# A two-layer graph network on one core: the sorted edge list is turned in two free PSUM banks at the norm's end, z statistics and table loads are placed elsewhere

## The chip, the core and the metric

One core of a Trainium2 chip runs the whole kernel. The metric is the device time of one execution in microseconds; the median of three runs before the change is 4383.87 us (4382.24 to 4384.48). One further execution was profiled, and all rows below come from it. The engines are called PE (TensorE), DVE (VectorE), ACT (ScalarE), POOL (GpSimd) and SP (SyncE).

## The reference

There are 12,500 nodes with 256 features and 212,500 edges sorted by target. The first layer sums the neighbours' rows, adds (1 + eps) of the own row, applies two dense layers, normalizes over the nodes (mean and variance of each feature), adds rows of x and normalizes each row. The second layer sums the rows of that result, each times its edge's weight, applies one dense layer and a ReLU, adds its input and normalizes each row again.

```python
agg = jax.ops.segment_sum(h[src], dst, num_segments=N)
z = (1.0 + eps_gin) * h + agg
z = jax.nn.relu(z @ W1 + b1) @ W2 + b2
z = (z - jnp.mean(z, axis=0)) * jax.lax.rsqrt(jnp.var(z, axis=0) + BN_EPS) * gamma + beta
x = _layernorm(x + z + h)                                        # h is x
gathered = edge_val[:, None] * x[edge_col]
support = jax.ops.segment_sum(gathered, edge_row, num_segments=N_NODES)
out = _layernorm(x + jax.nn.relu(support @ weight))
```

## The kernel before

**Three stages.** The first sum runs over 98 tiles of 128 target nodes. POOL gathers the source rows of 128 edges with one indirect DMA (L552) into a ring of 32 rows, each of two such columns, 830 rows in all, some 8.5 a tile; a quarter of the ring is eight rows. SP waits for each quarter's landing and passes it on (L456 to L463). DVE makes one-hot tiles that say which edge belongs to which of the tile's nodes (`ones_of_tile`, L891 to L920, the comparisons at L899). PE multiplies one-hots and gathered rows into one of two PSUM banks (`sum_tile`, groups at L1283, the row shared with the tile before at L1293, the own row at L1266). ACT copies the sum out (`summed`, L1598 to L1604). Then follow, one to three pairs of tiles later, the turn and two dense layers; ACT evacuates their result z into `z_pair`, which has two halves (`z_out`, L1616 to L1625), and stores it to DRAM (`keep_z`). DVE takes the statistics of each half (`z_stats`, L922 to L927). ACT may fill a half again only when the statistics of two pairs earlier are done.

**A sort beside it.** During the first sum DVE also sorts the edges into 49 buckets of 256 nodes for the second sum, in 47 blocks of 18 edge rows, one block to a pair of tiles. In a block `members` counts (L763 to L802), `places` finds each edge's place (L804 to L862), `take` copies them, and `keyed` (L875 to L889) builds with slot_is (L881), of_run (L884) and values (L887), six times a block, the operands with which PE packs the edges into runs (`pack`, L1361). ACT stages each block's runs to DRAM (`keep_runs`, `stage`). The order on DVE is written out by hand in `block` (L1019 to L1031): members, half of the block before's keyed, one-hots of the odd tile, the other half, one z statistic, places, take, one-hots of the next even tile. Each one-hot call first loads ten numbers of the tile from a table in SBUF into registers (`entry`, L377 to L382, recorded at L379); `entry2` (L384 to L389, recorded at L386) loads six for the second sum.

**The tail.** After the last block DVE finishes the last one-hots, computes where each run goes in the sorted list (`bucket_regions`, `run_targets`, L971 and L975) and which chunks of the list belong to which bucket (`chunk_rows`, L1008 to L1013), raises `s_targets`, and takes the statistics that are left. SP, once all 47 blocks are staged, reads all runs back with two DMAs (L500, L501) and then loads the norm's first groups (L477, L481). POOL puts the 47 runs into the sorted list in DRAM one after the other by indirect DMA (L590) and gathers the list back in 14 blocks of rows (L607).

**The norm.** When all z statistics are there, 25 groups of four tiles (the last of two) are scaled, turned on PE into half 0 or 1 of PSUM (`turn_group`, L1442 to L1452; banks 0 to 3 or 4 to 7), added to x and normalized on DVE and ACT, and stored to `x1_dram`.

**The list's turn.** Then the gathered list is made ready. A list entry is a pair: a key (256 times the row to gather, plus the place of the summing node in its bucket) and a weight.

```python
dve.wait_ge(s_rows2, 16 * BLOCKS)
for some in (slice(0, 4), slice(4, BLOCKS)):
    setup(nc.vector.tensor_copy(key_i[:, some, :], rows2[:, some, :, 0]))
...
for of in (from_f, into_f, None):
    for b0 in range(0, BLOCKS, 4):
...
act.wait_ge(s_list2, N_LIST2)
act.dma_start(w3s, w3.rearrange("(k p) n -> p k n", p=P)).then_inc(s_w3, 16)
```

DVE splits the keys in SBUF (L1136 to L1145), PE turns three lists (sources, places, weights) in 12 PSUM banks' worth of 128x128 blocks (`turn_lists`, L1462 to L1476), ACT copies each bank out (`lists_out`, L1765 to L1773) and then loads the last weight matrix w3. PE waits for w3 (L1480) before it opens the second sum; the count that PE raises at its opening (L1556) releases POOL's gathers.

**The second sum.** 49 buckets of two tiles: POOL gathers rows of `x1_dram` (L618), DVE makes weighted one-hots (L1154), PE multiplies (L1493), and the dense layer, ReLU and last norm follow for each bucket.

Of the kernel before, what the change touches and what calls it, by code (L numbers as in the profile page):

```python
# [6 lines left out]
P = 128  # L7
D = 256
KH = D // P
WIDE = D + 16  # L10
PAIR = 2 * P
RING = 32
# [42 lines left out]
def gnn(nc, x, src, dst, edge_weight, w1, b1, w2, b2, gamma, beta, eps_gin, w3, lists, stage_dram, z_dram, x1_dram, out):  # L55
# [29 lines left out]
    with ctx:  # L85
# [156 lines left out]
        KEYS_AT = AHEAD * 2 * WIDE  # L242
        assert 2 * BLOCKS * P <= AHEAD * 2 * WIDE and RING * 2 <= 4 * P
        key_i = ring_f[:, KEYS_AT:KEYS_AT + BLOCKS * P].bitcast(i32).rearrange("p (b n) -> p b n", n=P)
        key_hi = ring_f[:, KEYS_AT + BLOCKS * P:KEYS_AT + 2 * BLOCKS * P].bitcast(i32).rearrange("p (b n) -> p b n", n=P)
        from_f = ring_f[:, KEYS_AT + BLOCKS * P:KEYS_AT + 2 * BLOCKS * P].rearrange("p (b n) -> p b n", n=P)
        into_f = ring_f[:, KEYS_AT:KEYS_AT + BLOCKS * P].rearrange("p (b n) -> p b n", n=P)
# [98 lines left out]
        s_targets = sem("s_targets")  # L346
        s_run = [sem(f"s_run{h}") for h in range(2)]
        s_rows2 = sem("s_rows2")
        s_keys = sem("s_keys")
# [42 lines left out]
        N_LIST2 = 3 * N_INDICES  # L392

# [10 lines left out]
        NEW, HEAD, M4, M2, END, LOW, REP, SHARED, OFF, SWEEP = range(10)  # L404
# [6 lines left out]
        def _(sp):  # L411
# [108 lines left out]
            sp.wait_ge(s_list2, 1)  # L520
            for h in range(2):
                load_idx2(0, h)
            sp.wait_ge(s_list2, N_LIST2)
# [14 lines left out]
        def _(pool):  # L538
# [66 lines left out]
            pool.wait_ge(s_run[1], 16 * (NS - FORE))  # L605
            for b in range(BLOCKS):
# [31 lines left out]
        def _(dve):  # L638
# [236 lines left out]
            def keyed(k, parts):  # L875

                for q in parts:
# [1002 lines left out]
```

## Time and profile before

| what | value |
|---|---|
| median of three runs | 4383.87 us |
| profiled execution, its time | 4377.4 us |
| its span, first to last instruction | 4374.5 us |
| PE, DVE, POOL, ACT busy, share of the span | 78, 60, 73, 9% |
| mean granted clock of PE | 0.903 of full speed |
| first sum, norm, second sum, rough starts | 93, 2187, 2329 us |

Times in rows count from the start of the span. A busy share is an average over stages with different limits, so the rows further down look at one stage or one moment each.

### The profile page before, as it was taken

To read this page: it belongs to the slowest core of one execution; us is meant where nothing else is said; L and a number is where in the kernel's file an instruction comes from. 1 tells how busy PE (TensorE), PEld (TensorE's weight loads), DVE (VectorE), ACT (ScalarE), POOL (GpSimd) and SP (SyncE) were. 2 spreads that over 40 slices of the span, in tenths; PEclk is the share of its full clock that TensorE was granted. 3 is DMA by queue.
4 is the path that set the end of the run, shared out by engine and by line. 5 is a ranking of instruction groups with operands and counts; after the bars stand their busy time and mean duration, and the time that the engine had idled before them with its cause. 6 is when DMAs were issued, how large, how long until landed. Compare 5 with 4: busy or idle time off the path is not lost.

```text
span 4374.5 us, 69588 instructions
## 1 busy us (share of the span) xinstructions
PE 3432.7 (78%) x16131; PEld 2823.7 (65%) x16132; DVE 2605.9 (60%) x5746; ACT 411.9 (9%) x1055; POOL 3195.1 (73%) x3456
## 2 busy tenths in 40 slices
PE   2788787877778787877636888888888888888887
PEld 2666676766666676766435666676666666666666
DVE  3888787877878787877474344344344344343343
ACT  0000000000000000000151000000000000000001
POOL 6777777777777777777345777777777777777775
PEclk7888888888888898889758999999999999999998
DMA  5344444444444444444583344434434344434343
GB/s 146 112 123 116 121 118 118 118 119 120 116 121 116 121 115 121 118 119 119 161 292 111 113 115 120 119 115 120 120 115 120 117 118 119 120 114 120 114 120 99
DMA packets 305380, 540.19 MB, mean 123 GB/s; under 512 B 85290, under 2 KB 197790, under 8 KB 305326
## 3 DMA queue, kind: packets, MB, share of 16 engines
q0 software_dynamic: 159424, 434.52, 34.5%
q10 hardware_dynamic: 89348, 67.77, 5.0%
q1 hardware_dynamic: 56554, 37.24, 2.9%
q8 instruction: 26, 0.43, 0.0%
q14 instruction: 28, 0.23, 0.0%
HBM read 489.80 MB, written 46.88 MB: 123 GB/s over the span
## 4 chain that ended last, share of the span: by engine, by line
POOL 34%; issue 27%; DVE 24%; DVEq 6%; PE 3%; DMA 2%; ACT 1%; POOLq 1%; ACTq 1%; SPq 0%; PEldq 0%
POOL ring L618 32%; DVE work L887 5%; DVEq L379 5%; DVE slot_is L881 3%; DVE work L784 2%; DVE ps L809 2%; DVE place_f L813 2%; POOL ring L552 1%; PE ps L1493 1%; DVE ones_sb L899 1%; DVE work L884 1%; DMA x_dram<-ring 1%; PE ps L1283 1%; DMA ring<-x_dram,idx 1%; DVE zstats L926 1%
## 5 line engine op out<-in xcount | busy, mean ns | idle before, releaser
L552 POOL DMA_INDIRECT ring<-in_x,idx x1664 | 1586.4, 953 | 503.7 <-issue 473.3
L618 POOL DMA_INDIRECT ring<-x_dram,idx x1612 | 1524.1, 945 | 521.0 <-issue 489.5
L1493 PE MATMUL ps<-ring,work 128*128 x6448 | 1527.1, 392 | 334.3 <-SPq L528 332.1
L1493 PEld LDWEIGHTS ps<-ring,work 128*128 128x128 f32 x6448 | 1221.7, 194 | 625.0 <-issue 465.6
L1154 DVE TENSOR_SCALAR work<-ps,dstT,wT 128x256 f32<-128x256 f32 x1612 | 741.8, 534 | 1136.0 <-PE ps L1493 1065.7
L1283 PE MATMUL ps<-ring,ones_sb 128*128 x3324 | 899.2, 418 | 133.4 <-DVE ones_sb L899 71.4
L1283 PEld LDWEIGHTS ps<-ring,ones_sb 128*128 128x128 f32 x3324 | 676.2, 210 | 286.1 <-issue 186.3
L899 DVE SCALAR_TENSOR_TENSOR ones_sb<-ps,tile_base,dstT 128x256 f32<-128x256 f32 (+1 forms) x294 | 316.1, 1103 | 219.2 <-issue 205.7
L1366 PEld LDWEIGHTS ps<-work 128*128 128x128 f32 x3384 | 414.6, 191 | 14.6 <-DVE work L887 2.3
L1366 PE MATMUL ps<-work 128*128 128x128 f32 x3384 | 415.8, 274 | 1.4 <-DVE work L887 1.4
L1293 PE MATMUL ps<-ring,ones_sb 128*128 x384 | 152.7, 536 | 233.8 <-DVE ones_sb L899 217.5
L884 DVE TENSOR_TENSOR work<-ps,current 128x768 f32<-128x768 f32 x282 | 266.6, 946 | 0.0
L887 DVE TENSOR_TENSOR work<-slot_is,ps 128x768 f32<-128x768 f32 x282 | 265.6, 942 | 0.0
L1293 PEld LDWEIGHTS ps<-ring,ones_sb 128*128 128x128 f32 x384 | 88.0, 254 | 264.1 <-issue 252.5
L1623 ACT ACTIVATE z_pair<-ps,cols 128x256 f32 (+1 forms) x98 | 41.2, 471 | 1496.6 <-DVE zstats L926 1451.9
L1784 ACT ACTIVATE work<-ps 128x512 f32<-128x512 f32 x49 | 29.3, 597 | 1446.9 <-PE ps L1523 1446.9
L881 DVE TENSOR_TENSOR slot_is<-ps,current 128x384 f32<-128x384 f32 x282 | 154.8, 549 | 6.7
L590 POOL DMA_INDIRECT lists<-work,target x47 | 45.5, 967 | 113.2 <-DMA lists<-work,target 71.9
L809 DVE TENSOR_TENSOR ps<-ps,work 128x588 f32<-128x588 f32 x141 | 109.7, 778 | 21.4 <-DVE place_f L813 0.5
L813 DVE TENSOR_REDUCE place_f<-ps 128x12 f32<-128x588 f32 x141 | 108.7, 771 | 20.6
L1346 PE MATMUL ps<-hidT,w2s 128*128 128x256 f32 x392 | 115.5, 424 | 3.8 <-ACT hidT L1613 3.8
L1450 PE MATMUL ps<-ident,ones_sb 128*128 128x128 f32 x196 | 48.0, 426 | 83.8 <-DVE ones_sb L1077 68.9
(244 smaller groups left out, 2160.2 us busy)
## 6 DMA issues: line engine op xcount, KB each, us to landing
ring<-in_x,idx POOLq DMA_INDIRECT x1664
ring<-x_dram,idx POOLq DMA_INDIRECT x1612, 2.7
z_dram<-z_pair ACTq DMA_DIRECT2D x49, 256.0 KB, 3.1
ones_sb<-x_dram ACTq DMA_DIRECT2D x49, 256.0 KB
ring<-z_dram SPq DMA_DIRECT2D x24, 512.0 KB, 6.0
ring<-in_x SPq DMA_DIRECT2D x24, 512.0 KB, 7.0
x_dram<-ring ACTq DMA_DIRECT2D x24, 512.0 KB, 4.3
out<-ones_sb ACTq DMA_DIRECT2D x48, 256.0 KB
```

The lines of the kernel that those rows point to most:

```text
L379: _, values = nc.values_load_multi_w_load_instructions(table[0:1, ds(j, 1), :].rearrange("a t f -> a (t f)"), engines=[eng.engine], min_va ...
L552: nc.gpsimd.indirect_dma_start(out=ring[:, q, c, :], out_offset=None, in_=x, in_offset=bass.IndirectOffsetOnAxis(ap=idx[:, q, c:c + 1], ax ...
L618: nc.gpsimd.indirect_dma_start(out=ring[:, q, c, :], out_offset=None, in_=x1_dram, in_offset=bass.IndirectOffsetOnAxis(ap=idx[:, q, c:c + ...
L881: nc.vector.tensor_tensor(slot_is[:, q % 2, :, :], p_iota[:, 0:SLOTS].unsqueeze(1).to_broadcast([P, WIDTH, SLOTS]), current[:, 1, mine].un ...
L884: nc.vector.tensor_tensor(of_run[:, q, :, :], p_iota.unsqueeze(1).to_broadcast([P, WIDTH, P]), current[:, 0, mine].unsqueeze(2).to_broadca ...
L887: nc.vector.tensor_tensor(values[:, q, :, :, :], slot_is[:, q % 2, :, :].unsqueeze(3).to_broadcast([P, WIDTH, SLOTS, 2]), p_packed[:, :, m ...
L899: return nc.vector.scalar_tensor_tensor(out=to.rearrange("p b c n -> p (b c) n"), in0=p_iota.unsqueeze(1).to_broadcast([P, 2 * n, P]), sca ...
L1154: last = nc.vector.tensor_scalar(to[:, b, c, :], bucket_nodes, dstT[:, ds(at + b, 1), c], wT[:, ds(at + b, 1), c], ALU.is_equal, ALU.mult)
L1283: last = nc.tensor.matmul(wide, ones_of[:, b, c, :], summands[:, ds((p + b) & (RING - 1), 1), c, :].rearrange("p a d -> p (a d)"), start=F ...
L1293: nc.tensor.matmul(wide, shared_of[bank][:, 0, c, :], summands[:, ds((new + (RING - 1)) & (RING - 1), 1), c, :].rearrange("p a d -> p (a d)"),
L1366: last = nc.tensor.matmul(p_pack, of_run[:, q, c, :], values[:, q, c, :, :].rearrange("p n f -> p (n f)"), start=(q == 0 and c == 0), stop ...
L1493: last = nc.tensor.matmul(to[:, t * D:(t + 1) * D], ones_of[:, b, c, t * P:(t + 1) * P], ring[:, ds((p + b) & (RING - 1), 1), c, :].rearra ...
```

## The change

- `entry` takes a slice of the table's columns. The columns are reordered so that DVE loads seven (SHARED to SWEEP) and PE nine (NEW to REP).
- On DVE the load for a tile is made inside `keyed`, between of_run and values of the last part before that tile's one-hots; `ones_of_tile` gets the values.
- The statistics of z pairs 42 to 45 stand in DVE's tail at single places; the rest follows behind `chunk_rows` as before.
- `s_targets` is raised at the end of `run_targets`; a new semaphore `s_chunks` stands at the end of `chunk_rows`, and POOL waits for it ahead of the row gathers, PE ahead of the second sum.
- The two read-back DMAs go from SP to ACT, between the tile pairs 47 and 48.
- The list is turned unsplit, keys first and then weights, in PSUM banks 2 and 3 alternately, on PE directly behind the norm's last `turn_group`. DVE unpacks the keys from PSUM behind the norm's last factors; ACT copies the weights only. POOL's wait for the list inside the second sum goes away, as the keys no longer lie in the ring.

```diff
-        def entry(eng, j):
+        def entry(eng, j, columns):
...
-                table[0:1, ds(j, 1), :].rearrange("a t f -> a (t f)"), engines=[eng.engine], min_val=0, max_val=MOST,
+                table[0:1, ds(j, 1), columns].rearrange("a t f -> a (t f)"), engines=[eng.engine], min_val=0, max_val=MOST,
...
-        NEW, HEAD, M4, M2, END, LOW, REP, SHARED, OFF, SWEEP = range(10)
+        SHARED, NEW, HEAD, M4, M2, OFF, SWEEP, END, LOW, REP = range(10)
...
-            sp.wait_ge(s_staged, 16 * NS)
-            sp.dma_start(all_runs[:, 0:FORE, :], stage_dram[0:FORE, :, :].rearrange("s p n -> p s n")).then_inc(s_back[0], 16)
-            sp.dma_start(all_runs[:, FORE:NS, :], stage_dram[FORE:NS, :, :].rearrange("s p n -> p s n")).then_inc(s_back[1], 16)
...
-            sp.wait_ge(s_list2, 1)
+            sp.wait_ge(s_keys2, 1)
...
+            pool.wait_ge(s_chunks, 1)
             for b in range(BLOCKS):
...
-                        if q == AHEAD:
-                            pool.wait_ge(s_list2, N_LIST2)
...
+                    if tile is not None and q == parts[-1]:
+                        found = entry(dve, tile, MAKES)
                     dve.wait_ge(s_slot_is, PARTS * k + q + 1)
...
-                setup(nc.vector.scalar_tensor_tensor(out=target[:, :], in0=target_f[:, :], scalar=run_offset[:, 0:1], in1=run_begin[:, :],
-                                                     op0=ALU.add, op1=ALU.add))
-                sync()
+                nc.vector.scalar_tensor_tensor(out=target[:, :], in0=target_f[:, :], scalar=run_offset[:, 0:1], in1=run_begin[:, :],
+                                               op0=ALU.add, op1=ALU.add).then_inc(s_targets, 1)
...
-                    keyed(k - 1, range(PARTS // 2))
-                ones_of_tile(2 * k + 1, 1)
+                    second = keyed(k - 1, range(PARTS // 2), 2 * k + 1)
+                else:
+                    second = entry(dve, 2 * k + 1, MAKES)
+                ones_of_tile(2 * k + 1, 1, second)
...
-            keyed(NS - 1, range(PARTS // 2))
-            ones_of_tile(2 * NS + 1, 1)
-            keyed(NS - 1, range(PARTS // 2, PARTS))
-            ones_of_tile(2 * NS + 2, 0)
-            ones_of_tile(2 * NS + 3, 1)
+            second = keyed(NS - 1, range(PARTS // 2), 2 * NS + 1)
+            ones_of_tile(2 * NS + 1, 1, second)
+            first = keyed(NS - 1, range(PARTS // 2, PARTS), 2 * NS + 2)
+            z_stats(NS - 5)
+            z_stats(NS - 4)
+            ones_of_tile(2 * NS + 2, 0, first)
+            z_stats(NS - 3)
+            ones_of_tile(2 * NS + 3, 1, entry(dve, 2 * NS + 3, MAKES))
             regions_and_targets()
+            z_stats(NS - 2)
             chunk_rows()
-            with dve.Fori(NS - 5, DUOS - 1) as m:
+            for m in range(NS - 1, DUOS - 1):
                 z_stats(m)
...
+            dve.wait_ge(s_followed, 1)
+            for n in range(N_INDICES):
+                size = min(4, BLOCKS - 4 * n) * P
+                mine = slice(4 * n * P, 4 * n * P + size)
+                dve.wait_ge(s_rows2T, n + 1)
+                setup(nc.vector.tensor_copy(key_i[:, 0:size], ps[:, 2 + n % 2, 0:size]))
                 sync()
+                setup(nc.vector.tensor_scalar(idx2[:, mine], key_i[:, 0:size], 8, None, ALU.arith_shift_right))
                 sync()
+                nc.vector.scalar_tensor_tensor(out=into2[:, mine], in0=idx2[:, mine], scalar=-float(BUCKET),
+                                               in1=ps[:, 2 + n % 2, 0:size], op0=ALU.mult, op1=ALU.add).then_inc(s_keys2, 1)
...
+            def turn_lists():
+
+                pe.wait_ge(s_rows2, 16 * BLOCKS)
+                for column in range(2):
+                    for m in range(N_INDICES):
+                        n = column * N_INDICES + m
+                        if 2 <= n < N_INDICES + 2:
+                            pe.wait_ge(s_keys2, n - 1)
+                        elif n >= N_INDICES + 2:
+                            pe.wait_ge(s_list2, n - 1 - N_INDICES)
+                        for b in range(4 * m, min(4 * m + 4, BLOCKS)):
+                            last = nc.tensor.transpose(ps[:, 2 + n % 2, (b - 4 * m) * P:(b - 4 * m + 1) * P],
+                                                       rows2[:, b, :, column], ident[:, :])
+                        last.then_inc(s_rows2T, 1)
+            turn_lists()
             pe.wait_ge(s_u, NT)
...
-            pe.wait_ge(s_targets, 1)
+            pe.wait_ge(s_chunks, 1)
...
             two_tiles(NS, 5, False)
+            act.wait_ge(s_staged, 16 * NS)
+            act.dma_start(all_runs[:, 0:FORE, :], stage_dram[0:FORE, :, :].rearrange("s p n -> p s n")).then_inc(s_back[0], 16)
+            act.dma_start(all_runs[:, FORE:NS, :], stage_dram[FORE:NS, :, :].rearrange("s p n -> p s n")).then_inc(s_back[1], 16)
             two_tiles(NS + 1, 5, False, False)
...
+            for m in range(N_INDICES):
+                n = N_INDICES + m
+                size = min(4, BLOCKS - 4 * m) * P
+                act.wait_ge(s_rows2T, n + 1)
+                nc.scalar.activation(w2T[:, 4 * m * P:4 * m * P + size], ps[:, 2 + n % 2, 0:size], ACT.Copy).then_inc(s_list2, 1)
+            act.wait_ge(s_list2, N_INDICES)
             act.dma_start(w3s, w3.rearrange("(k p) n -> p k n", p=P)).then_inc(s_w3, 16)
```

## Rows read from the trace of the kernel before

**Rows 1.** Waits of POOL (us in total, times, longest), and its gathers (duration min/median/max ns).
```profile
POOL ring L552 <- PE ps L1283: 12.1, 13, 8.4
...
L552 POOL DMA_INDIRECT ring<-in_x,idx x1664: 940/946/2718, 7.1 to 2115.4; - x185
```
**Rows 2.** Chain that ended last (start us, us, what): two blocks' member comparison, 36 blocks apart.
```profile
285.17 2.00 DVE work L784
...
1829.19 1.99 DVE work L784
```
**Rows 3.** Waits of PE for DVE's one-hots, as in rows 1.
```profile
PE ps L1293 <- DVE ones_sb L899: 217.5, 52, 6.0
...
PE ps L1283 <- DVE ones_sb L899: 71.4, 63, 2.1
```
**Rows 4.** Waits as in rows 1; then the timeline: start, us, instruction, [idle before <-releaser].
```profile
PE ps L1278 <- ACT agg L1604: 21.5, 1, 21.5
...
2136.64 0.47 ACT L1623 ACTIVATE z_pair<-ps,cols 128x256 f32<-128x256 f32 x1 [61.02 <-DVE zstats L926]
```
**Rows 5.** Timeline of PE in tile 97: its first group, and its last step.
```profile
2152.82 1.90 PE L1283 MATMUL ps<-ring,ones_sb 128*128 x8
...
2159.97 0.59 PE L1266 MATMUL ps<-x_pair,self_term 128*128 128x256 f32 x2
```
**Rows 6.** Timeline from the norm's end to the second sum's first gather.
```profile
2313.64 0.42 DVE L1138 CAST ring<-work 128x512 int32<-128x512 f32 x1
...
2325.47 0.38 ACTq L1776 DMA_DIRECT2D work<-in_w  x1
...
2329.10 0.94 POOL L618 DMA_INDIRECT ring<-x_dram,idx  x1 [30.29 <-PEq L1556]
```
**Rows 7.** Table loads on DVE's queue (duration min/median/max ns): ten columns, then six.
```profile
L379 DVEq TENSOR_LOAD <-table x98: 2264/2282/3019, 48.1 to 2102.9; - x98
...
L386 DVEq TENSOR_LOAD <-table x49: 1384/1389/1411, 2325.5 to 4301.3; - x49
```
**Rows 8.** Timeline of DVE in one block: last keyed part, odd and even one-hots.
```profile
1066.78 0.55 DVE L881 TENSOR_TENSOR slot_is<-ps,current 128x384 f32<-128x384 f32 x1
...
1068.11 0.94 DVE L887 TENSOR_TENSOR work<-slot_is,ps 128x768 f32<-128x768 f32 x1
1070.06 3.31 DVE L899 SCALAR_TENSOR_TENSOR ones_sb<-ps,tile_base,dstT 128x256 f32<-128x256 f32 x3 [1.01 <-issue]
...
1095.27 3.29 DVE L899 SCALAR_TENSOR_TENSOR ones_sb<-ps,tile_base,dstT 128x256 f32<-128x256 f32 x3 [3.08 <-issue]
```
**Rows 9.** Timeline of SP's queue: first issue behind the last quarter's landing.
```profile
2120.19 0.48 SPq L461 DMA_DIRECT2D idx<-srcT  x1
```
**Rows 10.** Timeline of PE in one block, behind a wait and later.
```profile
1096.09 2.08 PE L1293 MATMUL ps<-ring,ones_sb 128*128 x4 [5.64 <-DVE ones_sb L899]
1099.29 3.79 PE L1283 MATMUL ps<-ring,ones_sb 128*128 x8 [1.12 <-DVE ones_sb L899]
...
1120.58 1.90 PE L1283 MATMUL ps<-ring,ones_sb 128*128 x8
```
**Rows 11.** Timeline: second read-back DMA, first run put, first row gather.
```profile
2142.95 3.15 SPq L501 DMA_DIRECT2D work<-stage_dram  x1
...
2155.99 1.00 POOL L590 DMA_INDIRECT lists<-work,target  x1 [39.41 <-DMA work<-stage_dram]
...
2281.21 0.99 POOL L607 DMA_INDIRECT work<-lists,chunk_row_i  x1 [6.01 <-DMA lists<-work,target]
```
**Rows 12.** Waits of ACT for the norm's groups, as in rows 1.
```profile
ACT ones_sb L1738 <- SPq L497: 21.0, 7, 3.4
```
**Rows 13.** DVE's groups by form in the first sum: count | busy us, mean ns | idle before.
```profile
L899 DVE SCALAR_TENSOR_TENSOR ones_sb<-ps,tile_base,dstT 128x2048 f32<-128x2048 f32 x97 | 228.0, 2351 | 4.8
...
L899 DVE SCALAR_TENSOR_TENSOR ones_sb<-ps,tile_base,dstT 128x256 f32<-128x256 f32 x194 | 92.9, 479 | 211.6 <-issue 203.0 <-PE ps L1266 8.5
```
**Rows 14.** Busy time in a stretch of the first sum: engines, then granted clock, DMA share, GB/s.
```profile
1100.00:1300.00 200.00, 166.24 (x853) 140.23 (x852) 161.16 (x308) 16.54 (x52) 153.07 (x170) 0.89 0.41 118
```

More of the change, by code:

```diff
@@ L241, in gnn @@
         ring_f = ring_rows[:, :, :, :].rearrange("p a c d -> p (a c d)")
[L242 to L247, printed above, removed]
+        assert BLOCKS * 2 * P <= NS * 2 * SLOTS and NS * 2 * SLOTS + 4 * P <= 8704 and RING * 2 <= 4 * P and LG <= 2
+        key_i = work[:, NS * 2 * SLOTS:NS * 2 * SLOTS + 4 * P].bitcast(i32)
         idx2 = srcT[:, :, :].rearrange("p r c -> p (r c)")
@@ L346, in gnn @@
         s_targets = sem("s_targets")
+        s_chunks = sem("s_chunks")
         s_run = [sem(f"s_run{h}") for h in range(2)]
         s_rows2 = sem("s_rows2")
-        s_keys = sem("s_keys")
+        s_keys2 = sem("s_keys2")
         s_rows2T = sem("s_rows2T")
@@ L391, in gnn @@
         N_INDICES = -(-BLOCKS // 4)
-        N_LIST2 = 3 * N_INDICES
         def at_group(g, t):
@@ L873, in take, with keyed @@
                 stand(dve)
-            def keyed(k, parts):
+            def keyed(k, parts, tile=None):
+                found = None
                 for q in parts:
@@ L889, in keyed, with ones_of_tile @@
                                             ALU.mult).then_inc(s_values, 1)
-            def ones_of_tile(j, bank):
-                new, head, m4, m2, _, _, _, shared, off, sweep = entry(dve, j)
+                return found
+            MAKES = slice(SHARED, SWEEP + 1)
+            def ones_of_tile(j, bank, found):
+                shared, new, head, m4, m2, off, sweep = found
                 counted = sweep * RING + off
@@ L1012, in chunk_rows @@
                 sync()
-                nc.vector.tensor_copy(table2[0:1, :, M22], pairs_to[0:1, 0:NBK]).then_inc(s_targets, 1)
+                nc.vector.tensor_copy(table2[0:1, :, M22], pairs_to[0:1, 0:NBK]).then_inc(s_chunks, 1)
             def regions_and_targets():
@@ L1022, in block @@
                 if old >= 1:
-                    keyed(k - 1, range(PARTS // 2))
-                ones_of_tile(2 * k + 1, 1)
+                    second = keyed(k - 1, range(PARTS // 2), 2 * k + 1)
+                else:
+                    second = entry(dve, 2 * k + 1, MAKES)
+                ones_of_tile(2 * k + 1, 1, second)
                 if old >= 1:
-                    keyed(k - 1, range(PARTS // 2, PARTS))
+                    first = keyed(k - 1, range(PARTS // 2, PARTS), 2 * k + 2)
+                else:
+                    first = entry(dve, 2 * k + 2, MAKES)
                 if old >= 5:
@@ L1030, in block @@
                 take(k)
-                ones_of_tile(2 * k + 2, 0)
-            ones_of_tile(0, 0)
+                ones_of_tile(2 * k + 2, 0, first)
+            ones_of_tile(0, 0, entry(dve, 0, MAKES))
             for k in range(5):
@@ L1208, in _ @@
             nc.vector.tensor_copy(bucket_nodes, iota_f[:, :]).then_inc(s_bucket_nodes, 1)
-            dve.wait_ge(s_list2, N_LIST2)
+            dve.wait_ge(s_list2, N_INDICES)
+            dve.wait_ge(s_keys2, N_INDICES)
             dve.wait_ge(s_bucket_nodes, 1)
@@ L1269, in sum_tile @@
             def sum_tile(j, bank, others):
-                new, head, m4, m2, end, low, rep, _, off, sweep = entry(pe, j)
+                new, head, m4, m2, off, sweep, end, low, rep = entry(pe, j, slice(NEW, REP + 1))
                 first = sweep * RING
@@ L1762, in _ @@
             keep_x1(NG - 1, LG, 0)
-            def lists_out():
-                act.wait_ge(s_followed, 1)
-                n = 0
-                for to in (idx2, into2, w2T):
-                    for b0 in range(0, BLOCKS, 4):
-                        size = min(4, BLOCKS - b0) * P
-                        act.wait_ge(s_rows2T, n + 1)
-                        nc.scalar.activation(to[:, b0 * P:b0 * P + size], ps[:, n % 4, 0:size], ACT.Copy).then_inc(s_list2, 1)
-                        n += 1
-            lists_out()
-            act.wait_ge(s_list2, N_LIST2)
+            for m in range(N_INDICES):
[4 more added lines that the diff above has]
+            act.wait_ge(s_list2, N_INDICES)
             act.dma_start(w3s, w3.rearrange("(k p) n -> p k n", p=P)).then_inc(s_w3, 16)
```

26 lines of the change are left out of this document (1 added, 25 removed).

## The prediction, written before the changed kernel was run

> **What bounds the kernel now.** I read the stages first, then who waits for whom, then the order of time around the places the diff names. The first sum (to about 2116 us) and the second (from 2329 us) are two long, even stretches; between them lie 213 us of tail, norm and list building. In the first sum POOL issues 1664 gathers of 0.95 us, and hardly one waits: PE held it up 12.1 us in all, 8.4 of them once at the start, and the last gather starts at 2115.4 us [rows 1]. So POOL sets that stage's pace, about 42.7 us for the 17 rows of a block of two tiles, and nothing the change does to DVE or PE can end the gathers sooner. DVE has almost the same period: its blocks start 42.89 us apart (36 intervals) [rows 2]. PE waits for DVE's one-hot tiles in every block, 217.5 us in one row [rows 3], plus 71.4 us at another line; that is 6.1 us a block. So PE follows DVE, and DVE is just too slow to make up the head start that POOL had. When the gathers end, PE has two tiles (96 and 97) still to sum.
>
> Those two tiles then don't start. PE stands 21.5 us for ACT's copy of tile 94's sum; ACT stands 61 us at the z evacuation before it, because z_pair has two halves and the older half's statistics are late; DVE comes to them only after it has made the targets and chunk rows, so that ACT goes on at 2136.64 us [rows 4]. Tile 97 is summed at 2160.56 us [rows 5]. From there to the norm, and through the norm, one chain runs (z stores, statistics, 25 groups, the turn of the lists, the load of w3), and the second sum starts at 2329.10 us [rows 6]. What shortens this chain shortens the kernel; the second sum is POOL's gathers again and is not touched.
>
> **The change, part by part.**
>
> *z statistics sooner.* Statistics 42 and 43 now stand ahead of tile 96's one-hots, 44 behind them, 45 ahead of the chunk rows. ACT's evacuations 42 and 43 are long done by then, so the four instructions of 42 and 43 cost DVE 1.5 us where it waited for PE anyway. PE no longer stands: 21.5 us off the chain [rows 4]. Late next is either PE's own work or the last rows' landing. The instructions of each statistic are the same, only their place changes.
>
> *Narrower and earlier table loads.* A table load of ten columns takes DVE 2282 ns, one of six 1389 ns [rows 7], so 223 ns a column; seven columns cost 1.61 us. Now the load before the odd tile leaves DVE idle 1.01 us and the one before the even tile 3.08 us [rows 8]. Both loads move into the keyed part, behind the issue of of_run and ahead of values; slot_is and of_run are then still to run, 1.33 us from the start of the one to the start of values [rows 8]. So 1.61 us meets at least 1.33 us of cover: idle there is 0 to 0.3 us. At the even tile some 0.8 us (3.08 less 2.28) stays for the wait and the address. A block gets 2.6 to 3.3 us shorter, 39.6 to 40.3 us, under POOL's 42.7. PE's load of nine columns saves 0.2 us, hidden in its wait.
>
> During the first sum this gains nothing, as POOL sets the pace; but PE catches up. Lag to be made up: with the stall alone gone, tile 97 would end at 2160.56 - 21.5 = 2139.1 us. With no lag it ends when its rows have landed: SP acts on the last quarter at 2120.19 us [rows 9], and from the first group of tile 97 to its end PE takes 2160.56 - 2152.82 = 7.7 us [rows 5], so 2127.9 us. The lag is 11.2 us over 46 blocks, 0.24 us a block; 2.6 us are there. So tile 97 ends 32.6 us sooner.
>
> Against that stands PE's clock. After a wait of 5.64 us for one-hots, the second group of PE's work here took 3.79 us where the same eight matmuls take 1.90 us later in the block, twice as long: the lower level, 1.2 GHz, against 2.4 [rows 10]. A PE that waits for the last quarter starts tile 97 so. I take 1.9 us, between 0 and 3.8 us (two groups).
>
> *Read-back moved from SP to ACT, targets signalled before the chunk rows.* Two DMAs, the longer with 3.15 us of issue [rows 11], now stand on ACT's queue behind the staging of block 46; behind them on ACT are the z evacuation 45 and tile 96's copy. If PE has caught up, block 46 is staged some 20 us before the gathers end, so neither is late; without that cover it costs up to 6 us (the two issues and the landing). SP, which only waits for tile 97 next, loses nothing. The runs are then put from about 2117 us instead of 2155.99, so the 125.2 us they take until 2281.21 [rows 11] end near 2242, and the 14 row gathers are done about 20 us before the norm's last group: still hidden. But 3.0 MB now land beside POOL's last gathers. The trace shows such a thing at the start, where the edge lists (3.4 MB) load: the slowest gather of all, 2.72 us instead of 0.95 [rows 1], stands there, 1.8 us over. I take 2 us, one such gather; the bounds are 0 and 5 us, about three.
>
> In the norm, groups that arrive late cost ACT 21.0 us in 7 waits [rows 12]. Runs that end some 40 us sooner leave the last third of its loads alone: 0 to 4 us, I take 1, since the runs move only 64 KB in 2.7 us.
>
> *Lists turned at the norm's end.* Before: DVE starts on the keys at 2313.64, eight instructions, then 12 bank turns; the last copy ends at 2325.47 and only then is w3 asked for (2.72 us), which holds POOL's start through PE [rows 6]. After: the first two banks are turned while DVE finishes the norm (banks 2 and 3, as the last group of two tiles needs only 0 and 1). DVE then unpacks four pieces. For 512 columns the multiply-add costs what the one-hots' form does, which reads PSUM too: 0.479 us for 256 columns and 1.045 ns for each more, from the two rows, so 0.75 us [rows 13]. The copy costs 0.42 us if it runs as the SBUF row [rows 6], 0.75 if PSUM makes it as slow as that; the shift, in SBUF, 0.43. That is 1.6 to 1.9 us, three times, 1.1 for the half piece and 0.3 of gaps: 6.2 to 7.2 us, so until 2319.8 to 2320.8. Then two full weight banks and a half one follow at some 1 us each: 2322.8 to 2323.8 against 2325.47. Gain 1.7 to 2.7 us, I take 2.0; 0 and 2.7 are the ends for the range. The Trainium skill (VectorE: DVE Perf Modes, Why PSUM operands drop a tier) says that fp32 operands in PSUM lose the faster modes; no row here shows such a copy out of PSUM. By that rule the copies cost the upper end, the gain is 1.7 us and the sum 31.4. What is late next is w3 itself, still loaded behind the last copy.
>
> **Sum.** 32.6 - 1.9 - 2 + 1 + 2.0 = 31.7 us. The profiled execution took 4377.4 us, 2.9 more than its span, so 4345.7; the median of the runs, 4383.87, lies 6.5 above it, so **4352 us**.
>
> **Rivals.**
> *Only the stall goes.* DVE gets no faster in effect, because the hoisted load holds values back and PE's packing with it, or PE or ACT takes over at the same pace. For: DVE and POOL have the same period, so a quarter of a microsecond decides. Against: PE's 6.1 us of waiting a block. 21.5 + 2.0 = 23.5 us: 4360 us.
> *ACT takes the stall over.* It waits for the staging and issues the read-back just when tile 96's copy is due. 23.5 - 6 = 17.5 us: 4366 us. Against: the copy isn't needed before tile 96 ends.
> *Nothing is left*: the tail is bound by something the chain hides, say the z stores; within 9 us of before. The chain gives no sign of it.
> *Slower, by the clock.* A PE that has caught up waits for each quarter of eight rows, about twice a block, and starts each time at the low level. Now the granted clock is 0.89 with one such start a block [rows 14]. One start costs half of 2.08 and of 3.79 us, 2.9 us [rows 10]. Without waits PE needs 42.9 - 6.1 = 36.8 us a block, one slow start included; two more give 42.6, just under POOL's 42.7. It decides from three more on: 45.5 us, 2.8 us x 46 blocks = 129 us lost against 31.7 won, 4481 us. But PE then no longer waits, and with it the slow starts end. The Trainium skill (TensorE: Matmul & The Clock Gate, HAM oscillation) tells of a kernel whose every short burst between DMA waits ran at the low clock; by that rule each batch here would start low, which is this rival's case.
>
> **Numbers.** Forecast 0.62; only the stall 0.20; ACT 0.07; nothing 0.06; slower 0.05. The forecast's ends are 32.6 + 4 + 2.7 = 39.3 us (4345) and 32.6 - 3.8 - 5 = 23.8 us (4360); with the second case and 1 to 3 us between runs the range is 4343 to 4364. About 0.2%, 8.8 us, is what a measurement of this kernel can tell from no change; faster by more than that is 0.89 (the first three), within it 0.06, slower 0.05.
>
> **What the profile would show.** PE's 21.5 us wait for ACT's copy gone; seven-column loads of 1.6 us and idle before the even one-hots under 1 us; PE waiting for SP's landed rows in the first sum instead of for DVE; tile 97 ending near 2130 us; runs put from 2117 us; from the norm's last group to the second sum's start some 2 us less. Wrong would be: DVE blocks still at 42.9 us at the stage's end, tile 97 after 2139 us, gathers longer than 0.95 us about the read-back for more than 5 us in sum, or a first sum past 2125 us.

## The result, and the profile after

The changed kernel takes **4363.31 us** (median of 5 runs, 4360.7 to 4364.46) against 4383.87: ratio 0.9953 (95% interval 0.994 to 0.9966), 20.6 us less, where 31.7 were forecast. 4363 us lies just inside the range. Measured again, beside other runs of the kernel before, the ratio was 0.9949 (0.9935 to 0.9963), 22.4 us less.

The longest waits of PE in the changed kernel (engine line <- releaser: us in total, times, longest):

```profile
PE ps L1498 <- SPq L521: 339.8, 314, 5.4
PE ps L1290 <- SPq L454: 325.0, 58, 45.0
```

POOL's gathers in its groups by line (count | busy us, mean ns | idle before):

```profile
L545 POOL DMA_INDIRECT ring<-in_x,idx x1664 | 1593.4, 958 | 504.2 <-issue 473.3 <-PE ps L1290 12.3 <-DMA idx<-in_src 3.9
L612 POOL DMA_INDIRECT ring<-x_dram,idx x1612 | 1528.5, 948 | 551.3 <-issue 490.2 <-PEq L1561 60.1 <-PE ps L1498 0.9
```

The table loads of PE and of DVE (duration min/median/max ns, first and last start):

```profile
L376 PEldq TENSOR_LOAD <-table x98: 2149/2156/2337, 45.2 to 2130.3; - x98
L376 DVEq TENSOR_LOAD <-table x98: 1602/1609/2286, 49.2 to 2080.3; - x98
```

Against [rows 3], PE hardly waits for one-hots in the first sum any more (13.4 and 9.6 us at its two lines instead of 71.4 and 217.5) but for SP's word that rows have landed (L454): it has caught up with POOL. The loads of seven columns take 1.61 us, as worked out from [rows 7]. The chain that ended last shows the last gather with its landing (start us, us, what):

```profile
2122.68 4.59 DMA ring<-in_x,idx
```

PE's timeline shows the end of the first sum (start us, us, instruction, [idle before]):

```profile
2128.13 6.95 PE L1290 MATMUL ps<-ring,ones_sb 128*128 x20 [16.18 <-SPq L454]
2134.92 0.59 PE L1273 MATMUL ps<-x_pair,self_term 128*128 128x256 f32 x2
...
2135.65 1.13 PE L1300 MATMUL ps<-ring,ones_sb 128*128 x4
...
2143.77 0.59 PE L1273 MATMUL ps<-x_pair,self_term 128*128 128x256 f32 x2
```

The 21.5 us stall of [rows 4] is gone. But what waited 16.18 us for the last landing is not tile 97: it is the second half of tile 96 (x20), then the tile's own row at 2134.92, and only behind that tile 97. PE's granted clock is 0.50 from 2128 to 2131 us, its lower level of 1.2 GHz, and 1.00 again from 2135 us on. Tile 97 ends at 2144.36 us, 20.7 us behind the last gather (2123.63); before, it was 44.2 us ([rows 1, 5]).

The turn of the list, timeline from the norm's end to POOL's first gather of the second sum:

```profile
2298.06 0.69 DVE L1146 CAST work<-ps 128x512 int32<-128x512 f32 x1
...
2299.25 0.69 DVE L1150 SCALAR_TENSOR_TENSOR dstT<-srcT,ps 128x512 f32<-128x512 int32 x1
...
2307.61 0.39 ACTq L1779 DMA_DIRECT2D work<-in_w  x1
...
2311.56 0.95 POOL L612 DMA_INDIRECT ring<-x_dram,idx  x1 [60.15 <-PEq L1561]
```

It takes 13.5 us instead of 15.5 [rows 6], and the load of w3 still stands last.

One thing is seen only over all runs: the second sum's gathers, whose code nobody changed, average 945 or 946 ns in some profiled executions and 948 in others, of whatever kernel (its length 2043 to 2046 or 2049 to 2050 us). The first sum's follow in the main (952 to 955 ns, or 955 to 958). Times of single executions differ by an estimated 5 to 8 us for that alone, worked out from these lengths. The 6.5 us by which the median before lay above the profiled execution may be of this kind; the other executions left no trace to show it. So the parts below are read as lengths of stages in one profiled execution each, and times against runs of the kernel before that were measured beside them.

| kernel (profiled execution) | ns a gather, first / second sum | last gather ends | tile 97 ends, after it | norm's start to second sum's | second sum |
|---|---|---|---|---|---|
| before | 953 / 945 | 2116.4 | 44.2 | 142.2 | 2045.4 |
| before_again | 953 / 945 | 2115.8 | 46.6 | 141.0 | 2043.7 |
| after | 958 / 948 | 2123.6 | 20.7 | 140.7 | 2050.0 |
| after_again | 954 / 945 | 2117.4 | 21.1 | 141.7 | 2044.5 |
| z_only | 952 / 945 | 2114.6 | 22.5 | 140.8 | 2045.8 |
| loads_only | 956 / 948 | 2120.0 | 23.8 | 142.6 | 2048.8 |
| list_only | 956 / 948 | 2119.1 | 42.8 | 141.0 | 2050.2 |
| no_loads | 955 / 948 | 2119.3 | 20.3 | 139.0 | 2049.8 |
| no_hoist | 955 / 945 | 2117.8 | 21.1 | 142.1 | 2045.2 |
| no_back | 955 / 945 | 2118.7 | 20.3 | 139.0 | 2043.3 |
| fine | 954 / 945 | 2116.4 | 16.9 | 142.3 | 2043.5 |
| fine_no_loads | 954 / 945 | 2116.9 | 23.4 | 139.5 | 2043.6 |
| early_w3 | 954 / 946 | 2117.0 | 21.2 | 132.2 | 2045.5 |
| best | 954 / 945 | 2117.3 | 17.6 | 132.8 | 2045.2 |

The norm's start is ACT's first affine of a group, the second sum's start POOL's first gather in it.

### The profile page after: what moved, and what is told of

It is laid out like the page before. It is cut to its first block, busy times and chain, and to the rows that moved or that the text cites. A ratio compares the mean times of both kernels' runs of the same rounds, so it can differ in the third digit from the quotient of the medians.

```text
span 4361.6 us, 69515 instructions
## 1 busy us (share of the span) xinstructions
PE 3410.1 (78%) x16117; PEld 2809.4 (64%) x16118; DVE 2603.8 (60%) x5750; ACT 413.7 (9%) x1049; POOL 3205.9 (74%) x3456
## 4 chain that ended last, share of the span: by engine, by line
POOL 65%; issue 22%; PE 7%; DMA 3%; POOLq 1%; DVE 1%; ACT 1%; ACTq 0%; SPq 0%; DVEq 0%; PEldq 0%
POOL ring L612 32%; POOL ring L545 32%; PE ps L1290 3%; PE ps L1498 2%; DMA x_dram<-ring 1%; PE ps L1373 1%; DMA ring<-x_dram,idx 1%; POOLq L621 1%; DMA ring<-in_x,idx 1%; DMA z_dram<-z_pair 1%; ACT ring L1731 1%; POOL ring L558 0%; POOLq L622 0%; PE ps L1340 0%; POOLq L396 0%
## 5 line engine op out<-in xcount | busy, mean ns | idle before, releaser
L1290 PE MATMUL ps<-ring,ones_sb 128*128 x3324 | 913.5, 423 | 362.9 <-SPq L454 325.0
L1290 PEld LDWEIGHTS ps<-ring,ones_sb 128*128 128x128 f32 x3324 | 679.0, 211 | 513.4 <-issue 413.3
L1373 PEld LDWEIGHTS ps<-work 128*128 128x128 f32 x3384 | 429.3, 197 | 18.5 <-DVE work L882 3.7
L1373 PE MATMUL ps<-work 128*128 128x128 f32 x3384 | 427.9, 279 | 2.5 <-DVE work L882 2.5
L1300 PE MATMUL ps<-ring,ones_sb 128*128 x384 | 110.1, 410 | 43.7 <-issue 33.8
L810 DVE TENSOR_SCALAR runs_i<-ranks_f 128x50 int32<-128x50 f32 x47 | 10.5, 222 | 214.5 <-ACT ranks_f L1676 214.5
L801 DVE TENSOR_TENSOR ps<-ps,work 128x588 f32<-128x588 f32 x141 | 109.7, 778 | 20.7
L805 DVE TENSOR_REDUCE place_f<-ps 128x12 f32<-128x588 f32 x141 | 108.7, 771 | 20.6
L1340 PE MATMUL ps<-aggT,w1s 128*128 128x256 f32 x392 | 109.8, 407 | 0.0
L1538 PE MATMUL ps<-work 128*128 128x256 f32 x392 | 104.3, 391 | 6.8 <-DVE ones_sb L1191 6.6
L1300 PEld LDWEIGHTS ps<-ring,ones_sb 128*128 128x128 f32 x384 | 65.8, 191 | 67.7 <-issue 62.1
```

The lines of the kernel that those rows point to most:

```text
L1290: last = nc.tensor.matmul(wide, ones_of[:, b, c, :], summands[:, ds((p + b) & (RING - 1), 1), c, :].rearrange("p a d -> p (a d)"), start=F ...
L1300: nc.tensor.matmul(wide, shared_of[bank][:, 0, c, :], summands[:, ds((new + (RING - 1)) & (RING - 1), 1), c, :].rearrange("p a d -> p (a d)"),
L1340: last = nc.tensor.matmul(p_hid[:, f * 2 * P:(f + 1) * 2 * P], w1s[:, k, f * P:(f + 1) * P], aggT[:, k, :], start=(k == 0), stop=(k == KH ...
L1373: last = nc.tensor.matmul(p_pack, of_run[:, q, c, :], values[:, q, c, :, :].rearrange("p n f -> p (n f)"), start=(q == 0 and c == 0), stop ...
```

## The experiments

**One part alone, on the kernel before.** z_only moves the z statistics as the change does:

```diff
+            z_stats(NS - 5)
+            z_stats(NS - 4)
             ones_of_tile(2 * NS + 2, 0)
+            z_stats(NS - 3)
             ones_of_tile(2 * NS + 3, 1)
             regions_and_targets()
+            z_stats(NS - 2)
             chunk_rows()
-            with dve.Fori(NS - 5, DUOS - 1) as m:
+            for m in range(NS - 1, DUOS - 1):
                 z_stats(m)
```

> The kernel before with the z statistics sooner, and nothing else. Theory: PE's 21.5 us wait for ACT's copy goes, and PE, still behind DVE, sums tiles 96 and 97 without a stop: tile 97 ends 22.8 us after the last gather (2160.56 - 21.5 - 2116.36). That is 2 us more than the 20.8 us of the changed kernel, where PE had caught up but had to wait for the last rows. So 4383.9 - 21.5 = 4362 us (4360 to 4364): nearly the whole gain of the change. Rival, the stall moves to another wait: 4370 us or more, with a wait over 5 us on PE or ACT behind 2116 us. On the first sum, whose last gather ended 7.3 us later after the change than before it: if the change did that (a faster DVE and PE slow POOL's gathers), it ends here within 2 us of 2116.4 us, as PE's lag is unchanged; if it is a difference between executions, it may fall anywhere from 2114 to 2126 us.

4354.04 us against 4376.61 beside it, ratio 0.995 (0.9936 to 0.9963): 22.6 us less, all of the change's gain (the 4362 us expected count from 4383.87, as do the times expected of the next two). Tile 97 ended 22.5 us after the last gather (22.8 expected). Its timeline of PE, tile 96's second half and tile 97's end:

```profile
2123.34 4.50 PE L1287 MATMUL ps<-ring,ones_sb 128*128 x20
...
2136.53 0.59 PE L1270 MATMUL ps<-x_pair,self_term 128*128 128x256 f32 x2
```

The 20 matmuls have no wait ahead of them and take 4.50 us, not 6.95: a PE that lags comes to them without a pause, at a granted clock of 1.00. It comes later, though: 9.7 us after the last gather starts, where the changed kernel is there after 5.5.

loads_only takes the narrower table slices and the hoist alone:

```diff
-                new, head, m4, m2, _, _, _, shared, off, sweep = entry(dve, j)
+                shared, new, head, m4, m2, off, sweep = found
...
+                    if tile is not None and q == parts[-1]:
+                        found = entry(dve, tile, MAKES)
```

> The kernel before with the table loads narrower and hoisted, and nothing else. Theory: PE catches up with the gathers as in the changed kernel (PE's waits for DVE's one-hots fall from 217 us to under 30, waits for landed rows appear), but tile 96 still waits for statistics that stand behind the targets and the chunk rows. DVE ended these at about 2123.5 us in the changed kernel; ACT's evacuation, its copy and 23.9 us of PE's work (2136.64 to 2160.56 before) follow, so tile 97 ends near 2150 instead of 2160.6: about 4373.5 us (4370 to 4377). With 21.5 from the statistics alone the parts would then sum to 32, and the whole to 23: they buy the same time. Rival, the faster DVE and PE slow the gathers by 7.3 us as the two traces seem to say: 4380 us, with the last gather at 2123 us or later.

4356.11 us against 4376.61, ratio 0.9953 (0.9939 to 0.9966): 20.5 us less, twice what was expected, and again the whole gain. Its timeline says why. ACT's evacuation behind the statistics:

```profile
2119.16 0.47 ACT L1633 ACTIVATE z_pair<-ps,cols 128x256 f32<-128x256 f32 x1 [58.84 <-DVE zstats L932]
```

And PE behind ACT's copy, in the same view:

```profile
2120.48 0.37 PE L1288 MATMUL ps<-zeros 1*128 1x257 bf16 x1 [21.84 <-ACT agg L1614]
...
2143.20 0.59 PE L1276 MATMUL ps<-x_pair,self_term 128*128 128x256 f32 x2
```

PE did catch up (it waits for one-hots 20 us in all), and the stall is still there, 21.84 us long, but it ends at the last gather's end (2120.0). I had put the late statistics some 6 us later; the trace has them early enough that the stall lies almost wholly beside the wait for rows. So each part alone gains 20.5 to 22.6 us, and both together no more: they buy the same time.

list_only turns the list as the change does, with nothing else:

```diff
+                nc.vector.scalar_tensor_tensor(out=into2[:, mine], in0=idx2[:, mine], scalar=-float(BUCKET),
+                                               in1=ps[:, 2 + n % 2, 0:size], op0=ALU.mult, op1=ALU.add).then_inc(s_keys2, 1)
...
-            lists_out()
-            act.wait_ge(s_list2, N_LIST2)
+            act.wait_ge(s_list2, N_INDICES)
```

> The kernel before with the sorted list turned at the norm's end, and nothing else. Theory: from the first key instruction to POOL's first gather of the second sum 13.5 us instead of 15.4, and nothing else moves: 4382 us (4380.5 to 4383.2). Rival, the turn lies beside the load of w3 and gains nothing: 4383.9 us. Its first sum is that of before to the instruction, so its last gather tells how far 2116.4 us moves from execution to execution; if only the change moved it, within 2 us.

4373.98 us against 4376.61, ratio 0.9994 (0.9985 to 1.0003): 2.6 us, in line with 1.9 but not told from nothing by time alone. From the first key instruction to the first gather it took 13.55 us. Its second use was the gathers:

```profile
L547 POOL DMA_INDIRECT ring<-in_x,idx x1664 | 1590.0, 956 | 503.3 <-issue 472.7 <-PE ps L1278 12.1 <-DMA idx<-in_src 3.8
L613 POOL DMA_INDIRECT ring<-x_dram,idx x1612 | 1528.7, 948 | 521.4 <-issue 490.3 <-PEq L1548 30.3 <-PE ps L1485 0.9
```

With the first sum of before, it still gathers at 956 and 948 ns.

before_again is the kernel before, unchanged.

> The kernel before once more. If the 7.3 us by which the first sum ended later after the change are a difference between executions, the last gather of this one lies away from 2116.4 us, by about what its time lies above the 4377.4 us of the profiled execution; if they are the change's, it ends within 2 us of 2116.4 us.

```profile
L552 POOL DMA_INDIRECT ring<-in_x,idx x1664 | 1586.0, 953 | 503.6 <-issue 472.3 <-PE ps L1283 13.2 <-DMA idx<-in_src 3.8
L618 POOL DMA_INDIRECT ring<-x_dram,idx x1612 | 1523.9, 945 | 523.6 <-issue 490.7 <-PEq L1556 32.8
```

4376.19 us, its last gather at 2115.8: within 2 us of 2116.4, as was to be seen if the 7.3 us are the change's. But its time lies no higher than 4377.4 either, so the other case would have looked the same, and this run alone tells nothing. list_only speaks for the execution, and the next run does so more plainly.

**The change again, and without the loads.**

> The changed kernel once more, beside the three below. 20.6 us under the kernel before of the same call (18 to 23). Its gathers tell whether the longer first sum belongs to the change: the kernel before gave 953 ns a gather twice, the statistics alone 952, but the list's turn alone, whose first sum is that of before, 956. If the rate is the execution's, this one lies anywhere from 952 to 958 ns; if it is the table loads', again at 956 to 958.

4352.58 us against 4375.0. Its gathers took 954 and 945 ns and ended at 2117.4, 6.2 us sooner than in the first trace of the same kernel. The six kernels with a PE that has caught up and 945 or 946 ns in the second sum end their gathers at 2117.4 us on average, the four that lag at 2115.9: 1.5 us of the 7.3 may be the change's, most of the rest is the execution's.

no_loads is the change with ten-column loads ahead of the one-hots, the reverse of loads_only's diff.

> The changed kernel with the table loads as before (ten columns, ahead of the one-hots), the other three parts kept. Theory: PE lags behind the gathers again, which costs little: with the statistics alone tile 97 ended 22.5 us after the last gather, with all of the change 20.8 us. So 1.7 us more than the changed kernel in this call (0.5 to 3). My forecast's term for the same thing was 11.1 us. Rival, a PE that has caught up slows the gathers (958 against 953 ns, 7.3 us in the first sum): then this one is 3 to 6 us faster than the changed kernel, with its gathers at 952 or 953 ns.

4351.65 us, ratio 0.9941 (0.9927 to 0.9954): 0.9 us less than the changed kernel, within the spread (4345.71 to 4357.06). Tile 97 ended 20.3 us after the last gather, not later than with the loads. Neither the 1.7 us more that were expected nor the rival's 3 to 6 us less are there: with the statistics sooner, the loads are worth nothing that shows. The time alone would not carry that, since this kernel's norm was 2.6 us shorter for another reason (see the read-back).

no_hoist keeps the seven columns, but loads them ahead of the one-hots again:

```diff
-                    if tile is not None and q == parts[-1]:
-                        found = entry(dve, tile, MAKES)
...
-                return found
+                return entry(dve, tile, MAKES) if tile is not None else None
```

> The changed kernel with seven-column table loads that stand ahead of the one-hots again, not inside the keyed part: narrower alone. Theory: two loads a block at 0.67 us less make a DVE block 1.3 us shorter, five times the 0.24 us a block that PE needs to catch up, so PE has caught up by the end all the same: it waits for landed rows at the end as in the changed kernel, tile 97 ends 20.5 to 21.5 us after the last gather, and the time is within 1.5 us of 4352.6. Rival, only the hoist lets PE catch up: PE's waits for one-hots stay near 200 us and it does not wait for the last rows.

4349.69 us (4349.52 to 4354.9), ratio 0.994 (0.9927 to 0.9954). That is 1.4 us under the lower end expected, and its five times lie in two clusters 5 us apart, so the time tells little. (The profiled execution is in the upper cluster and gathers at 945 ns, so the gathers are not all that moves a time.) The waits of PE tell more:

```profile
PE ps L1288 <- SPq L454: 319.1, 55, 47.6
```

So narrower loads alone let PE catch up; the hoist was not needed for it.

**What stands behind the last landing.** fine lets PE sum tile 96's whole pairs of rows before it waits for the tile's last row:

```diff
                     if g == HEADS // 2:
-                        pe.wait_ge(s_landed, end + first)
+                        pe.wait_ge(s_landed, m2 + first)
                         stand(pe)
...
+                pe.wait_ge(s_landed, end + first)
+                stand(pe)
                 with pe.If(m2 < end):
                     add(m2, last_of[bank], 1)
```

> The changed kernel, but PE's second half of a tile waits only for its whole pairs of rows, and for the tile's last row by itself ahead of that row. Tile 96 has its pairs up to row 823, the last of the quarter before, and only its last row, 824, in the last quarter. Theory (what my forecast missed: PE has 16.3 us of work after the last landing, 6.95 of it the second half of tile 96): four of the five rows of that half are summed before the landing, and tile 97 ends some 4 us sooner (3 to 5.5; 15.3 to 17.8 us after the last gather instead of 20.8), so the whole is 4 us shorter than the changed kernel. Rival, that work isn't what sets the end (the clock stays at its low level longer, or the chain to the norm waits for something else): under 1.5 us.

4348.3 us, 4.3 less than the changed kernel beside it; tile 97 ends 16.9 us after the last gather instead of 21.1. PE's timeline:

```profile
2104.48 3.63 PE L1290 MATMUL ps<-ring,ones_sb 128*128 x16
2120.54 2.07 PE L1290 MATMUL ps<-ring,ones_sb 128*128 x4 [12.43 <-SPq L454]
2122.40 1.06 PE L1273 MATMUL ps<-x_pair,self_term 128*128 128x256 f32 x2
```

16 of the 20 matmuls now run ahead of the landing; the four behind it take 2.07 us, at a granted clock of 0.50, as long as the four behind a wait in [rows 10].

> The changed kernel with the finer wait, but with the table loads as before. Theory: the loads bought nothing only because PE, once it had caught up, had to stand for the last landing and then ran 6.95 us where a PE that lagged came 1 to 2 us late and ran the same 20 matmuls in 4.50 us. With the finer wait a PE that has caught up has only 12.3 us left behind the landing, and one that lags gains nothing from it: tile 97 ends 20 to 22.5 us after the last gather as without the finer wait, not 16.9, and the whole is 4 us slower than with both (2.5 to 5.5). Rival, the loads buy nothing here either: within 1.5 us of the 4348.3 us.

(The edit is fine's on no_loads.) Tile 97 ends 23.4 us after the last gather, 6.5 us later than in fine; 3.2 of them are only a PE that lagged more than in no_loads (20.3). The time is 4353.5 us against 4377.9, 24.4 us less than before where fine had 26.7. So by the stage the loads now buy time; by the whole only 2.3 us, and the intervals overlap (0.9931 to 0.9958, 0.9928 to 0.9955), since its norm is 2.7 us shorter than fine's. The next run bears on that.

**The read-back.** no_back issues it from SP behind its last rows, and lets the runs wait for the chunk rows:

```diff
-            act.wait_ge(s_staged, 16 * NS)
...
+            sp.wait_ge(s_staged, 16 * NS)
...
-            pool.wait_ge(s_targets, 1)
+            pool.wait_ge(s_chunks, 1)
```

> The changed kernel with the read-back issued by SP after its last rows, as before, and the runs put only when the chunk rows are made. Theory: this part buys and costs nothing: the runs start some 12 us later, the rows of the list are still all there before the norm's end, and the last gathers' length doesn't change: within 1.5 us of the changed kernel's 4352.6. Rival, my forecast's terms: 3.0 MB beside the last gathers cost 2 us and a norm less disturbed gains 1; then this one ends its gathers 2 us sooner, and its norm takes 1 us more.

4349.62 us, ratio 0.9935 (0.9922 to 0.9949), 28.3 us under the kernel before beside it, some 3 to 6 us better than the changed kernel (the intervals overlap). The gathers did not end sooner (2118.7), so the read-back cost them nothing that shows; but the norm was 2.7 us shorter, the opposite of the forecast's term. The timeline of the same groups of the norm in after_again (x1 stores on ACT's queue, the last row gather, the affine that came late):

```profile
2236.18 0.39 ACTq L1737 DMA_DIRECT2D x_dram<-ring  x1
...
2240.14 0.95 POOL L601 DMA_INDIRECT work<-lists,chunk_row_i  x1 [0.30 <-issue]
...
2242.70 0.81 ACT L1746 ACTIVATE ones_sb<-ring,shift,scale 128x512 f32 x1 [5.71 <-SPq L493]
...
2245.73 0.39 ACTq L1737 DMA_DIRECT2D x_dram<-ring  x1
```

And in no_back:

```profile
2236.33 0.39 ACTq L1736 DMA_DIRECT2D x_dram<-ring  x1
...
2240.45 0.81 ACT L1745 ACTIVATE ones_sb<-ring,shift,scale 128x512 f32 x1 [3.33 <-SPq L493]
...
2243.49 0.39 ACTq L1736 DMA_DIRECT2D x_dram<-ring  x1
```

From one store to the next 9.6 us against 7.2, just where after_again's 14 row gathers run (2223.8 to 2241.1), with the DMA engines at a share of 1.02 there against 0.92 here. Busy time of that stretch (PE, PEld, DVE, ACT, POOL, then granted clock, DMA share, GB/s), in after_again:

```profile
2223.00:2241.00 18.00, 5.89 (x24) 4.70 (x24) 13.80 (x54) 8.96 (x18) 13.28 (x14) 0.50 1.02 344
```

In no_back:

```profile
2223.00:2241.00 18.00, 5.90 (x24) 4.71 (x24) 13.80 (x54) 9.45 (x19) 6.70 (x7) 0.50 0.92 308
```

In after, after_again, fine and no_hoist the row gathers end near 2240 to 2251 us, and from the norm's start to the second sum's it is 141.7 us on average. In no_loads, fine_no_loads and no_back, also with the list turned, they begin at 2258 us or later: 139.2 us. Runs put sooner bring the row gathers into the stretch where the norm still loads its groups. All fourteen traces bear this out, store by store: in the six whose row gathers begin 58 to 70 us after the norm's start, one or two steps from a store to the next take 8.1 to 9.8 us, beside the gathers or just behind them, and later where the gathers are later (fine, best); in the eight whose gathers begin at 90 us or later no step exceeds 7.8 us. The length of the whole norm follows less cleanly. Up to the first key instruction it is 127.2 to 128.7 us in the six and 125.4 to 127.4 in the eight, 128.0 against 126.2 on average; list_only, with late row gathers, has 127.4. How the gathers hold up the loads is not shown; the DMA share is the only sign.

**Versions that beat both.** early_w3 frees the ring for POOL before the turn, and waits for w3 where it is first used:

```diff
+            pe.sem_inc(s_added2, RING)
             turn_lists()
...
-            pe.wait_ge(s_w3, 16)
...
-            pe.sem_inc(s_added2, RING)
             bucket(0, 0, 0)
             bucket(1, 1, 1)
+            pe.wait_ge(s_w3, 16)
```

> The changed kernel, but PE frees the ring for POOL ahead of the turn of the lists, and waits for w3 only before the first use of it, in the third bucket. Theory: POOL's start was held by nothing but PE's wait for w3 and the turn; free of it, POOL starts when the first 512 indices have landed and the last x1 is stored, near 2303.2 us on the changed kernel's clock instead of 2311.6, and the whole is 8 us shorter (6.5 to 9). DVE's one-hots still start after the last weights' copy, so PE begins some 5 us behind POOL and makes it up, as it waits 340 us for landed rows in that sum. Rival, that start can't be made up or the index load is late: under 3 us.

4343.27 us against 4375.0, ratio 0.9926 (0.9912 to 0.9939): 9.3 us less than the changed kernel. From the norm's start POOL starts 132.2 us later instead of 141.7, and the second sum is no more than 1 us longer. best joins it with fine:

> The changed kernel with both the finer wait for tile 96's rows and the ring freed ahead of the turn, w3 awaited in the third bucket. The two lie one behind the other on one chain (tile 97's end, the norm, the second sum's start), so they add: 4.3 + 9.3 = 13.6 us under the changed kernel, 4339 us where that took 4352.6, 36 us under the kernel before (34 to 38). Rival, they meet at one wait (the read-back of the list, the last x1's store): 10 us or less together.

**4341.95 us** against 4377.9, ratio 0.9919 (0.9906 to 0.9933), 36.0 us less than before; 36 were expected. Tile 97's end (17.6) and the norm (132.8) both keep their gain.

## Why the prediction was right or wrong

**The stall** (21.5 us): right. z_only shows 22.6 us, with tile 97 where 21.5 puts it. **Narrower loads** (1.61 us, idle ahead of values 0 to 0.3 us, PE catches up): right; idle ahead of values was 1.7 us in all over 282 instructions.

**The catch-up** (11.1 us) is the step that failed: "With no lag it ends when its rows have landed", 7.7 us later. Only tile 97 was taken to need the last quarter. Tile 96's last row lies in it too, PE waits for it with half a tile in hand, and so 16.2 us of work stood behind the landing, not 7.7 + 1.9: 6.6 us too little in this term. fine takes the 16 matmuls away from there and gets 4.2 of the 6.6 back, which shows the cause; the rest of tile 96 still stands there. And the pause cost the clock: 6.95 us at the low start against 4.50 without one. In place of 11.1 us the loads brought tile 97 forward by about 1 us: with them it ends 20.3 to 21.2 us after the last gather (five executions whose PE waits there for all of tile 96's second half), without them 20.3, 22.5 and 23.4. They bought nothing that shows in the time (no_loads), though each part alone seems to buy all: alone, the loads pull the stall ahead until the landing covers it. Adding a lag and a stall was wrong; what counts is the later of PE's own end and the end of the landing with what is bound to it. The place forecast for tile 97, near 2130 us, was 13.6 us after the last gather; the two traces have 20.7 and 21.1. The sign named for a miss, tile 97 after 2139 us, came in the first trace (2144.4) only because its gathers ended 7.3 us later; in the second it ends at 2138.5.

**The clock** (1.9 us): right in kind, 2.45 us; over five executions with such a pause of 14.4 to 16.3 us the 20 matmuls took 6.49 to 7.60 us, so 2.0 to 3.1 us more than 4.50. The rival "slower, by the clock" did not come: the granted clock of the middle stretch, 1100 to 1300 us, rose from 0.89 [rows 14] to 0.91. "Only the stall goes" (4360 us, 0.20) gave the time, but not the way: PE did catch up. That 4363 us lies inside the range is owed to this rival, which makes the upper end, and is luck in that: the forecast's own way had 4345 to 4360 us.

**The read-back**: 2 us beside the last gathers did not show (they took 0.94 to 0.98 us); the norm's term had the wrong sign, some 1.8 to 2.5 us of loss against a gain of 1. I weighed the staged runs (64 KB in 2.7 us) and not the row gathers behind them.

**The list** (2.0 us): 13.5 us instead of 15.5, by the right path (before_again itself took 14.8, so one trace holds to some 0.6 us). The copies out of PSUM took 0.69 us and the multiply-adds 0.69, where the forecast had 0.42 to 0.75 and 0.75. The Trainium skill (VectorE: DVE Perf Modes, Why PSUM operands drop a tier) has fp32 operands in PSUM lose the faster modes, and the trace agrees: the copy took 0.42 us out of SBUF [rows 6].

**The sum**, from before_again to after_again, whose second sums gather at the same 945 ns: tile 97 behind the last gather -25.5, last gather +1.6, from there to the norm +0.4, norm with the list +0.7, second sum +0.8: -21.8 us of span, where -31.7 was forecast. Of the 9.9 missing, some 5.3 lie in the tail and 3.7 in the norm with the list. From the first trace of the kernel before, which gathers at 945 ns too, the span falls by 23.1 us, with 7.0 missing in the tail and 2.5 in the norm with the list, so this split holds to some 2 us. The median was missed by 11 us, much as the sum was.

## What to carry to other kernels

When a stall is removed and a lag made up on the same engine, don't add them: take the later of the engine's own end and the last arrival, and list everything that waits for that arrival, by row and not by tile. A wait for a whole piece ahead of work that needs only its first rows costs as much as that work: 4.2 us here. And before a step is moved sooner, follow its successors too: here 14 row gathers, hidden at the end of the norm, stood in the way in its middle.

## What the runs showed that was not expected

The same gathers take 945 or 948 ns on average, by execution: 5 us over 1612 of them; what sets it stays open, no run here tells. A PE that came to tile 96's second half 2 us later than one that had caught up (no_loads) ended as early, because the other's pause of 14.4 to 16.3 us cost it 2.0 to 3.1 us of clock; one that came 4 to 5 us later (z_only, fine_no_loads) ended some 2 us later. And 14 row gathers of 17 us in all, off every chain, made a step of the norm take up to 9.8 us, against 7.8 at most elsewhere, when they ran while its loads did.
